# Moving mask products to GpSimd and reordering the middle of a one-layer language-model tower

## The edit

`kq_cols` and `wv_diag` are computed by POOL instead of DVE, the first before its first power, the second after it. The moments of the last tile move out of DVE's front into the attention, ahead of the fourth `shift(0, k)`; POOL's power for them moves behind `low_w1(2)`, and `u_h0` behind `low_w1(3)`; `low_w1(4)` to `(7)` follow. `residual_coefficients` moves behind `shift(1, 1)`. In the middle ACT takes the first residual before it switches to GELU and the third one after the first tile's four GELUs; DVE makes `double_norm(1)` before `residual(2)`, and the row splits and `double_norm(2)` come before `base_rows(1)`; PE turns the third tile before it routes the second, and runs `first_down(1)` after `first_up(2)` and `route(2)`.

```diff
@@ POOL @@
             pool.wait_ge(key_zero, 2)
+            pool.wait_ge(cols_in, 16)
+            pool.wait_ge(mask_ready, 1)
+            pool.wait_ge(kq_zero, 1)
+            G.tensor_scalar(kq_cols[:, 0:2, 0:B * H]...).then_inc(kq_ready, 1)
+            G.tensor_scalar(kq_cols[:, 2:4, 0:H], ...).then_inc(kq_ready, 1)
             pool.wait_ge(var_ready, 1)
             G.tensor_tensor(rstd[:, 1, 0:2], var[:, 1, 0:2], neg_half[:, 0:2], ALU.pow).then_inc(rstd_ready, 1)
+            pool.wait_ge(wv_in, 16)
+            G.tensor_tensor(wv_diag[:]..., wv_rows[:]..., head_mask[:]..., ALU.mult).then_inc(diag_ready, 1)
...
-            pool.wait_ge(var_ready, 2)
-            G.tensor_tensor(rstd[:, 0], var[:, 0], neg_half[:], ALU.pow).then_inc(rstd_ready, 1)
...
             weigh_values(1)
+            pool.wait_ge(side_ready, PAIRS - 1)
+            pool.wait_ge(last_side, 2)
+            for e in range(1, 3):
+                low_w1(e)
+            pool.wait_ge(var_ready, 2)
+            G.tensor_tensor(rstd[:, 0], var[:, 0], neg_half[:], ALU.pow).then_inc(rstd_ready, 1)
+            low_w1(3)
             pool.wait_ge(base_coef, 1)
             for i in range(NT):
                 G.tensor_scalar(u_h0[:, i], ...).then_inc(u_ready, 1)
-            pool.wait_ge(side_ready, PAIRS - 1)
-            pool.wait_ge(last_side, 2)
-            for e in range(1, E):
+            for e in range(4, E):
                 low_w1(e)
             for i in range(NT):
                 root(i, 1)
@@ ACT @@
+            take_residual(0)
             nc.scalar.activation(warm2[:], iota_part[:], ACT.Gelu)
-            take_residual(0)
...
             first_gelu(0, 1)
-            take_residual(2)
             first_gelu(0, 2)
             first_gelu(0, 3)
+            take_residual(2)
             take_rows(1)
             take_rows(2)
@@ DVE @@
             hot_symbols(1)
-            (kq_cols, two instructions and their waits)
             hot_symbols(2)
             (xn)
             hot_symbols(3)
-            (wv_diag and its wait)
             (xn_t, cls)
-            (moments of h0[:, 2], var[:, 0])
...
             spread_keys(1)
-            residual_coefficients()
             spread_keys(2)
...
             for k in range(PAIRS):
+                if k == PAIRS - 1:
+                    last_moments()
                 shift(0, k)
                 closest_keys(2, k)
             shift(1, 0)
             shift(1, 1)
+            residual_coefficients()
             normalise_heads(0)
...
             split_rows(0)
+            double_norm(1)
             residual(2)
-            double_norm(1)
             read_logits(0)
+            split_rows(1)
+            double_norm(2)
             base_rows(1)
-            double_norm(2)
-            split_rows(1)
             read_logits(1)
@@ PE @@
             for f in range(FT):
                 first_up(1, f)
+            turn_rows(2)
             route(1)
-            turn_rows(2)
-            first_down(1)
             for f in range(FT):
                 first_up(2, f)
             route(2)
+            first_down(1)
```

More of the change, by code:

```diff
@@ L451, in _ @@
             pool.wait_ge(key_zero, 2)
+            pool.wait_ge(cols_in, 16)
+            pool.wait_ge(mask_ready, 1)
+            pool.wait_ge(kq_zero, 1)
+            G.tensor_scalar(kq_cols[:, 0:2, 0:B * H].rearrange("p g (b h) -> p g b h", b=B),
+                            head_mask[:].unsqueeze(1).unsqueeze(1).to_broadcast([P, 2, B, H]), wk_col, None,
+                            ALU.mult).then_inc(kq_ready, 1)
+            G.tensor_scalar(kq_cols[:, 2:4, 0:H], head_mask[:].unsqueeze(1).to_broadcast([P, 2, H]), wq_col, None,
+                            ALU.mult).then_inc(kq_ready, 1)
             pool.wait_ge(var_ready, 1)
             G.tensor_tensor(rstd[:, 1, 0:2], var[:, 1, 0:2], neg_half[:, 0:2], ALU.pow).then_inc(rstd_ready, 1)
+            pool.wait_ge(wv_in, 16)
+            G.tensor_tensor(wv_diag[:].rearrange("p (h e) -> p h e", h=H), wv_rows[:].unsqueeze(1).to_broadcast([P, H, HD]),
+                            head_mask[:].unsqueeze(2).to_broadcast([P, H, HD]), ALU.mult).then_inc(diag_ready, 1)
             def low_w1(e):
@@ L733, in _ @@
             hot_symbols(1)
[L734 to L741, removed]
             hot_symbols(2)
@@ L747, in _ @@
             hot_symbols(3)
-            dve.wait_ge(wv_in, 16)
-            V.tensor_tensor(wv_diag[:].rearrange("p (h e) -> p h e", h=H), wv_rows[:].unsqueeze(1).to_broadcast([P, H, HD]),
-                            head_mask[:].unsqueeze(2).to_broadcast([P, H, HD]), ALU.mult).then_inc(diag_ready, 1)
             dve.wait_ge(xnt_done, 1)
@@ L754, in _ @@
                                    op1=ALU.add).then_inc(cls_ready, 1)
[L755 to L760, removed]
             dve.wait_ge(select_ready, 1)
@@ L867, in base_rows, with last_moments @@
                 V.tensor_tensor(acc[:, i], h1[:, i], acc[:, i], ALU.add).then_inc(acc_step, 1)
+            def last_moments():
+                dve.wait_ge(h0_ready, 2)
+                step(V.bn_stats(stats[:, 2], h0[:, 2]))
+                settle()
+                step(V.bn_aggr(mv[:, 2], stats[:, 2]))
+                settle()
+                V.tensor_scalar(var[:, 0], mv[:, :, 1], EPS, None, ALU.add).then_inc(var_ready, 1)
             spread_keys(0)
             spread_keys(1)
-            residual_coefficients()
             spread_keys(2)
```

## The computation

```python
h = tok(weight, x, end_ids)
h = h + attn(layernorm(h))    # 8 heads of 16; logits -(q - k)^2 / 4; softmax; @ Wm; + its own input
h = h + ffn(layernorm(h))     # layernorm, router, top 2 of 8 experts, softmax gates,
                              # gelu(h @ W1[e] + b1[e]) @ W2[e] + b2[e], + its own input
```

## Where the time went without the edit

| | us |
|---|---|
| median of 3 runs | 92.09 (91.79 to 92.10) |
| the profiled execution | 92.10 |
| its span, first to last instruction | 90.4 |
| busy PE / DVE / ACT / POOL | 75.8 / 64.6 / 50.5 / 22.3 |

### Its profile

How to read it: one execution, slowest core, us unless ns; L and a number is a source line. 1 busy time by engine, 2 the same in 40 slices (tenths; PEclk the granted TensorE clock), 3 DMA queues, 4 the chain that set the end, 5 groups by cost and what they waited for, 6 DMA issues and landing times.

```text
span 90.4 us, 1675 instructions
## 1 busy us (share of the span) xinstructions
PE 75.8 (84%) x536; PEld 69.8 (77%) x536; DVE 64.6 (71%) x210; ACT 50.5 (56%) x115; POOL 22.3 (25%) x59
## 2 busy tenths in 40 slices
PE   0058499999699998776999999999999999899920
PEld 0034266877399997675999999999999999899910
DVE  0598999979987976773389999987831313879960
ACT  0554838769996994646497163544536270068830
POOL 6840403299999340450000000000000000000000
PEclk9999999999999999999999999999999999999997
DMA  0669999963810000000000000000000000006783
GB/s 5 70 217 385 384 294 290 301 221 58 366 47 0 0 0 4 0 0 0 7 0 0 0 0 0 11 0 0 0 0 0 0 7 0 0 0 232 296 299 101
DMA packets 8312, 8.12 MB, mean 90 GB/s; under 512 B 1456, under 2 KB 6256, under 8 KB 8176
## 3 DMA queue, kind: packets, MB, share of 16 engines
q1 hardware_dynamic: 7584, 7.93, 28.1%
q10 hardware_dynamic: 720, 0.09, 0.7%
HBM read 5.92 MB, written 2.11 MB: 89 GB/s over the span
## 4 chain that ended last, share of the span: by engine, by line
PE 69%; DVE 14%; ACT 7%; DMA 3%; issue 2%; DVEq 0%
PE ps L1237 20%; PE ps L1266 8%; PE ps L1220 5%; PE ps L1221 5%; PE ps L1222 5%; PE ps L1061 4%; PE ps L1104 4%; PE ps L1186 3%; DMA ends_i<-in_end_ids 3%; ACT prob L545 3%; PE ps L1172 3%; PE ps L1078 3%; DVE prob L699 2%; PE ps L1039 2%; PE ps L1089 1%
## 5 line engine op out<-in xcount | busy, mean ns | idle before, releaser
L643 ACT ACTIVATE prob<-ps,ffn_cols 128x384 f32<-128x384 f32 x28 | 14.9, 587 | 13.7 <-PE ps L1222 13.7
L1237 PE MATMUL ps<-w_f,prob 128*128 128x128 f32 x168 | 19.7, 275 | 0.0
L1237 PEld LDWEIGHTS ps<-w_f,prob 128*128 128x128 f32 x168 | 19.6, 192 | 0.0
L940 DVE SCALAR_TENSOR_TENSOR acc<-ps,gate,acc 128x128 f32<-128x128 f32 x24 | 7.9, 349 | 10.0 <-PE ps L1237 10.0
L1220 PE MATMUL ps<-hn_hi,w_hi 128*128 128x384 f32 x28 | 10.0, 357 | 0.0
L647 ACT ACTIVATE w_f<-ps 128x256 f32<-128x256 f32 x16 | 6.2, 386 | 6.7 <-PE ps L1266 5.7
L1221 PE MATMUL ps<-hn_lo,w_hi 128*128 128x384 f32 x28 | 9.4, 336 | 0.0
L1222 PE MATMUL ps<-hn_hi,w_lo 128*128 128x384 f32 x28 | 9.4, 336 | 0.0
L1104 PE MATMUL ps<-v_cnt,prob 128*128 128x128 f32 x72 | 8.8, 275 | 0.0
L458 POOL TENSOR_TENSOR w_lo<-w_f,w_hi 128x512 fp32r<-128x512 f32 x7 | 8.7, 1272 | 0.0
L1104 PEld LDWEIGHTS ps<-v_cnt,prob 128*128 128x128 f32 x72 | 8.5, 193 | 0.0
(11 more groups left out here) (169 smaller groups left out, 128.4 us busy)
## 6 DMA issues: line engine op xcount, KB each, us to landing
w_f<-in_w SPq DMA_DIRECT2D x4, 512.0 KB, 6.7
w_f<-in_w SPq DMA_DIRECT2D x8, 256.0 KB, 7.0
out_y<-w_f SPq DMA_DIRECT2D x6, 256.0 KB, 2.5
cls_all<-cls_dram SPq DMA_DIRECT2D x1, 1024.0 KB, 4.9
b_rows<-in_b SPq DMA_DIRECT2D x1, 512.0 KB, 6.0
out_y<-w_f SPq DMA_DIRECT2D x4, 128.0 KB, 2.3
wm_sb<-in_wm ACTq DMA_DIRECT2D x1, 64.0 KB, 2.3
emb<-in_weight SPq DMA_DIRECT2D x1, 32.0 KB, 2.8
```

The costliest lines, as they stand in the source:

```text
L643: nc.scalar.activation(hid[:, e % 2, f], ps[:, f, 0:ROWS], ACT.Gelu, bias=b1_col[:, e, f:f + 1]).then_inc(gelu_ready, 1)
L940: V.scalar_tensor_tensor(out=acc[:, i], in0=ps[:, down_bank(e, i), 0:D], scalar=gate[:, i, e:e + 1], in1=acc[:, i], op0=ALU.mult, op1=ALU. ...
L1237: mm = M(ps[:, down_bank(e, i), 0:D], hid[:, e % 2, f, tile(i)], w2_f[:, e, f], start=(f == 0), stop=(f == FT - 1))
```

## Measured

Faster: a run takes 1.3% less time than it did.

The changed kernel takes **90.78 us** (median of 4 runs, 90.65 to 90.87), the one before 92.06 beside it (4 runs, 91.79 to 92.10): a ratio of 0.9866, 95% interval 0.9844 to 0.9889. It is faster by 1.3%.

What follows compares the result with a forecast made beforehand. PE is full from 47 us; before that the order of waits up to the first expert-1 product decides. 0.60 lost and 1.52 gained make 0.92: 92.10 - 0.92 = 91.18, so 91.2 us, own range 90.8 to 91.55, overall 90.75 to 91.9.

Steps and rivals of the forecast that it cites:

- The sum: Up to the first expert-1 product: 0.60 us lost ahead of hn of tile 0, 1.52 gained behind it, 0.92 earlier.
- The middle: From hn of tile 0 to the first expert-1 product: +8.49 us instead of +10.01, 1.52 gained.
- The front: VectorE's list before the attention: four pieces leave it, query remainder 0.53 us earlier, bounds 0.2 and 0.67.
- The mis-sized term: The front's advance carried to the last tile's moments in the attention: 0.53 us, so they start at 25.07.
- POOL's list as the price: GpSimd's new order after the moments: first root ends at 34.77, hn of tile 0 starts 0.60 us later, at 34.81.
- ACT's copy gains nothing: ScalarE's take_residual(0) ahead of its switch to GELU gains nothing, its copy being no longer last.
- Rival, the collision: GpSimd's first power waits for VectorE's hot_symbols, ends at 11.32, xn starts at 11.35; about 91.8 us; chance 0.20.
- Rival, half a middle: Delays of hn of tile 2 take away half of the 1.52 us; 91.9 us; chance 0.07.
- Rival, the clock: Longer PE hole ahead of turn_rows(0) lowers TensorE's clock: up to 3.6 us more, 93 to 94.8; chance 0.07.

Runs made afterwards that it cites:

- before_third: The kernel before, unchanged, profiled once more (a third look at when the logit products speed up): 91.63 us.
- old_vector_order: The changed kernel with VectorE's old order in the middle; PE and ScalarE keep the new order: 91.85 us, ratio 0.9984 to the kernel before.
- down_early: The changed kernel with PE's first_down(1) again ahead of first_up(2) and route(2): 91.01 us, ratio 0.9887 to the kernel before.
- front_alone: The changed kernel with the old middle order of ScalarE, VectorE and PE; new front and GpSimd list stay: 92.36 us, ratio 1.0044 to the kernel before.
- low_first: The changed kernel with four low_w1 on GpSimd ahead of its wait for the moments, not two, and one behind the power: 89.33 us, ratio 0.9718.
- late_residual: The changed kernel with ScalarE's first residual copy again behind the switch to GELU: 90.70 us, ratio 0.9857 to the kernel before.
- low_first_late_residual: low_first with ScalarE's first residual copy again behind the switch to GELU: 89.63 us, ratio 0.9738 to the kernel before.
- early_power: The changed kernel with one extra, unread one-column power on GpSimd ahead of kq_cols: 91.13 us, ratio 0.9908 to the kernel before.
- moments_in_front: middle_alone with kq_cols and wv_diag on GpSimd; moments, coefficients and GpSimd's other work as before the change: 89.56 us, ratio 0.9741.
- middle_alone: The kernel before with only the new middle order of ScalarE, VectorE and PE: 89.99 us, ratio 0.9796.

## Afterwards

### Why the prediction was right, step by step

- **The sum.** 91.2 was forecast and 90.78 measured, by the mechanism that the text gave: less ahead of POOL, more lost in its list, more won behind `hn`. Measured against the earlier trace rows, `hn` of tile 0 came 0.21 later (forecast 0.60) and the stretch behind it was 1.55 shorter (forecast 1.52): 1.34, not 0.92. That the sum comes so near is in part luck, because the forecast knew nothing of the step. Against `before_third`, which has it at 18.27 and the change at 18.49, `hn` came 0.92 later and the first expert-1 product 0.63 earlier (42.88 against 43.51). So the mechanism is worth some 0.6 there, or 0.76 counted from `hot_symbols(1)`, less than the 0.92 of the sum; the other 0.71 of the 1.34 also lies between two executions of the kernel before.
- **The middle** is the best step: expert 1 at +8.46, forecast +8.49; `hn` of tile 1 at +3.24 (37.66), as forecast. PE turned tile 1 at +3.64, began `first_down(0)` at +3.81, and `first_up(2)` at +6.42, forecast +6.55. Small misses cancel. `old_vector_order` and `down_early` show which edits carry it; the forecast's reason, tile 2's products under the GELUs of tile 1, is only 0.36 of it, and VectorE's order is 1.01.
- **The front**, forecast to give 0.53: `xn` at 10.71 (forecast 10.65), the query remainder at 14.11 (14.08), so 0.50 there (this execution also starts 0.05 later, as said above). At the first reduce 0.63 (17.01 against 17.64), and with the step at the same moment 0.33 at the reduce that counts, inside the bounds of 0.2 and 0.67: PE, which paces the attention, does not follow wholly, as the text said of the low end.
- **The mis-sized term** is the front's advance as it reaches the moments. The text carried 0.53 to them (25.07); they started at 24.55, because the products' step came 2.3 us earlier in the profiled execution. With the step as in `before_third` the old order would have started them at 24.90 (its reduce at 24.39 and 0.51, as in the prediction), so the front by itself brought 0.35 (0.48 counted from `hot_symbols(1)`). From there to `hn` it took 9.87, forecast 9.74: the power 0.79 later (0.79), 0.86 long; `low_w1(3)` 1.28 (1.24); four `low_w1` 4.96 (4.97); `hn` at 0.58 behind the start of `root` (0.57); and, not forecast, 0.20 of waiting for `base_shift`. So `hn` came at 34.42 and not 34.81.
- **POOL's list as the price** was right in kind: `front_alone` loses by it, and `low_first` gets 1.45 back by two more `low_w1` ahead of the wait. The forecast priced it against before (0.60), and so never said how much the change left lying.
- **ACT's copy gains nothing**: right (`late_residual`), and for the reason given (`low_first_late_residual`).
- **Rival, the collision:** there by all that the rows say, but not at its price. The first power took 1.11, not 1.02, and `early_power` takes away the other reading, a first use. But it ended at 10.67, not past 11.2, the two `hot_symbols` kept 1.29 together, and `xn` came 0.06 later than forecast, 0.05 of which is this execution's later start. A blocking of one by the other, as the Trainium skill has it in the section cited above, would have cost 0.5.
- **Rival, half a middle:** `hn` of tile 2 did not hold PE up; PE waited 0.42 once, for ACT's `hn_t`.
- **Rival, the clock:** the hole grew by 1.22, to 1.49 (forecast 1.13). The granted clock stayed at 1.00, but as that column does not show the step either, the durations decide: the six products right behind the hole took 0.83 as before, and the 8-product stretches at 38.23 and 39.13 took the same 1.06 as in the earlier trace rows.

What stays open is how much of the 1.3% is the change and how much the step. `before_third`, with the early step, took 91.63, 0.85 above the change, of which 0.27 is its longer output stage (last section). Among the profiled executions the late step (20.8) stands in two of four with the old front (the first four rows of the table) and in none of the nine with the new one (17.25 to 19.52), nor in `moments_in_front`, which has a part of it; whether the new front makes the late one rarer, or chance did, these runs do not say.

### What to carry to other kernels

When work that an in-order engine does in spare time is put behind a wait, count what it will still owe when the wait ends, and give it as much of that work ahead of the wait as fits: here 2.9 us of idle GpSimd became 1.75 us on the critical path, and two `low_w1` moved ahead of the wait gave it back. An edit of the middle of a chain is worth only what the wait that ends last lets through, so the same copy was worth nothing with GpSimd late and 0.3 us with GpSimd on time. Before a difference between two traces is put down to an edit, profile the unchanged kernel again: more than half of the 1.00 us by which a reduce moved belonged to no step of the argument.

### What the hardware showed that was not expected

- The moment at which PE's back-to-back products of 384 columns go from 0.32 to 0.17-0.20 us each differed between executions of one program by 2.5 us (18.27 and 20.76), worth 0.66 at the reduce and about 0.65 in the time, with a granted clock of 1.00 through that stretch.
- A small VectorE instruction seems to be held by GpSimd: `base_scale`, three columns wide, took 0.16 in the kernel before and 0.43 in the changed one, where it began at 27.03 beside `low_w1(3)` (26.16 to 27.44) and ended with it, at 27.46. It took 0.43 or 0.44 in all nine kernels that have this order, and 0.16 or 0.17 in the others. The 0.27 would account for POOL's 0.20 of waiting for `base_shift`. No run was made to tell it apart.
- The 64 products of the output stage took 7.5 us in some profiled executions (before, changed, `down_early`, `middle_alone`) and 7.8 in others (`before_third`, `low_first`, `early_power` and seven others), whatever the change. `low_first` lost 0.27 of its 1.75 there, which is most of why its profiled time (89.24) is only 1.54 better than the change's.
